# Graph network on one core: 16 of every 1,024 gathered rows fetched by SyncE instead of GpSimd

### What is the reference?

```python
f0 = x0 @ Wl1_0 * a * inv8                        # node table, 64 scalars
f1 = einsum('num,uv->nvm', x1, Wl1_1) * a * inv32 # and 32 vectors of 3
e0, e1 = f0[edge_src], f1[edge_src]               # the gather: one row of 160 per edge
h = silu(edge_scalars @ Wfc1); w = h @ Wfc2       # 192 weights per edge
mid0 = w0 * e0 * sh0
mid1 = w3 * einsum('eum,em->eu', e1, sh1)
mid2 = w1 * e0 * sh1
mid3 = w2 * e1 * sh0
# segment sums of the four over edge_dst, a product, a residual, a layernorm
```

### What does the change do?

The last of the eight tiles of a half body is gathered with 112 rows. The other 16 rows are fetched by SyncE: it loads 16 indices to one partition (`row_at`), reads them into registers, eight at a time, and starts one transfer of one row (640 bytes) at each register's address. ScalarE and VectorE wait for a further semaphore (`s_row`) in every second step.

```diff
+ROWS = 16
+RREGS = 8
...
+        row_at = sb("row_at", [1, 2, ROWS], i32)
...
+            at_regs = [sp.alloc_register(f"sp_row{j}") for j in range(RREGS)]
+
+            def rows_of(l, b, half):
+
+                B = NB * l + b
+                sp.wait_ge(s_ftab, 16 * NG * (l + 1))
+                sp.wait_ge(s_rowat[half], 16 * (B + 1))
+                sp.sem_inc(s_rowgo, 1)
+                for j in range(0, ROWS, RREGS):
+                    sp.load(at_regs, row_at[0:1, half, j:j + RREGS])
+                    for i, reg in enumerate(at_regs):
+                        at = sp.snap(reg, min_val=0, max_val=N - 1)
+                        p = P - ROWS + j + i
+                        sp.dma_start(e_src[p:p + 1, 2 * half + 1, U - 1, :], ftab[ds(at, 1), :]).then_inc(s_row[half], 16)
+
             def load_half(l, b, half, first):
                 B = NB * l + b
+                sp.dma_start(row_at[0:1, half, :], src_rows[0:1, ds((b * 2 + half) * ROWS, ROWS)]).then_inc(s_rowat[half], 16)
...
             def layer_loads(l):
+                for half in range(2):
+                    rows_of(l, 0, half)
                 with sp.Fori(1, NB) as b:
                     for half in range(2):
                         load_es(l, b, half, False)
                         load_half(l, b, half, False)
+                        rows_of(l, b, half)
...
-                        pool.indirect_dma_start(out=e_src[:, q, u, :], out_offset=None, in_=ftab,
-                                                in_offset=bass.IndirectOffsetOnAxis(ap=idx[:, half, k:k + 1], axis=0)
+                        r = slice(0, P - ROWS if k == 2 * U - 1 else P)
+                        pool.indirect_dma_start(out=e_src[r, q, u, :], out_offset=None, in_=ftab,
+                                                in_offset=bass.IndirectOffsetOnAxis(ap=idx[r, half, k:k + 1], axis=0)
...
                     act.wait_ge(s_gath[q], 64 * (B + 1))
+                    if k == 1:
+                        act.wait_ge(s_row[half], 16 * ROWS * (B + 1))
...
                 vec.wait_ge(s_gath[q], 64 * (B + 1))
+                if q % 2 == 1:
+                    vec.wait_ge(s_row[q // 2], 16 * ROWS * (B + 1))
```

More of the change, by code:

```diff
@@ L73, in odd_groups, with gnn @@
     return sum(len(tiles_of(g)) > 1 for g in range(n))
-def gnn(nc, x_nodes, x_ta, x_tb, src_t, sh_t, es0_t, es1_t, dst_t, dst_rows, attr, wts0, wts1, ftab, out):
+def gnn(nc, x_nodes, x_ta, x_tb, src_t, src_rows, sh_t, es0_t, es1_t, dst_t, dst_rows, attr, wts0, wts1, ftab, out):
     fp32, i32 = mybir.dt.float32, mybir.dt.int32
@@ L193, in gnn @@
         s_gath = [sem(f"s_gath{k}") for k in range(4)]
+        s_rowat = [sem(f"s_rowat{k}") for k in range(2)]
+        s_row = [sem(f"s_row{k}") for k in range(2)]
+        s_rowgo = sem("s_rowgo")
         s_go = sem("s_go")
@@ L1034 @@
     src_t = by_tile(np.pad(src, (0, pad)))
+    src_rows = np.pad(src, (0, pad)).reshape(NS // 2, 2 * SE)[:, 2 * SE - ROWS:].reshape(1, -1)
     sh_t = by_tile(np.pad(np.asarray(edge_attr_4), ((0, pad), (0, 0))))
@@ L1071 @@
     arrays, args = {}, []
-    for name, a in (("x_nodes", x_m), ("x_ta", x_ta), ("x_tb", x_tb), ("src_t", src_t), ("sh_t", sh_t), ("es0_t", radial(edge_attr_16)),
+    for name, a in (("x_nodes", x_m), ("x_ta", x_ta), ("x_tb", x_tb), ("src_t", src_t), ("src_rows", src_rows), ("sh_t", sh_t), ("es0_t", radial(edge_attr_16)),
                     ("es1_t", radial(edge_attr_8)), ("dst_t", dst_t), ("dst_rows", dst_rows),
```

### Where does the old version spend its time?

The page is one execution under the profiler, slowest core; times in us unless marked ns, Lnnn a source line. Parts: engine busy times, 40 slices in busy tenths (PEclk is TensorE's granted clock), DMA queues, the critical chain, the costliest instruction groups (busy, mean ns, idle before and its releaser), DMA issues.

```text
span 2151.6 us, 56976 instructions
## 1 busy us (share of the span) xinstructions
PE 1915.4 (89%) x17391; PEld 1624.6 (76%) x17392; DVE 1677.2 (78%) x4501; ACT 1488.4 (69%) x5259; POOL 1510.8 (70%) x1593
## 2 busy tenths in 40 slices
PE   8998998998898988988888988988989889899886
PEld 6787777777777777777767877777777777777776
DVE  4788888888888888887637888888888888888875
ACT  2687777777777777776446877777777777777764
POOL 4677777777777777777146777777777777777761
PEclk9999999999999999999959999999999999999999
DMA  6233333333333333333122333333333333333321
GB/s 176 63 75 75 74 75 74 74 75 74 74 75 74 75 74 74 75 74 73 24 56 66 75 75 74 74 75 74 74 75 74 75 74 74 75 74 75 74 66 38
DMA packets 162663, 158.02 MB, mean 73 GB/s; under 512 B 85603, under 2 KB 136216, under 8 KB 162618
## 3 DMA queue, kind: packets, MB, share of 16 engines
q0 software_dynamic: 75264, 128.55, 24.9%
q1 hardware_dynamic: 87130, 28.40, 5.6%
q10 hardware_dynamic: 224, 0.47, 0.1%
HBM read 151.19 MB, written 6.10 MB: 73 GB/s over the span
## 4 chain that ended last, share of the span: by engine, by line
issue 21%; DVE 20%; POOL 20%; PE 18%; DMA 15%; ACT 3%; DVEq 2%; POOLq 1%; ACTq 0%; SPq 0%
POOL e_src L360 20%; DMA e_src<-ftab,idx 14%; PE PS L867 9%; DVE msg L692 3%; PE PS L859 3%; DVE hot L594 3%; DVE t L665 3%; PE PS L910 2%; PE PS L850 2%; DVE p L689 2%; DVE msg L699 2%; DVE hT L649 2%; DVE msg L691 1%; DVE msg L696 1%; ACT e_sh L405 1%
## 5 line engine op out<-in xcount | busy, mean ns | idle before, releaser
L360 POOL DMA_INDIRECT e_src<-ftab,idx x1568 | 1483.1, 946 | 543.0 <-issue 467.9
L867 PEld LDWEIGHTS PS<-hot,msg 128*97 128x97 f32 x12544 | 1135.0, 169 | 302.0 <-issue 168.9
L867 PE MATMUL PS<-hot,msg 128*97 128x97 f32 x12544 | 1194.8, 254 | 158.9 <-ACT msg L412 81.5
L412 ACT ACTIVATE msg<-p,sh 128x64 f32<-128x64 f32 x3136 | 790.7, 335 | 410.2 <-DVE p L689 409.8
L405 ACT ACTIVATE e_sh<-e_src,sh 128x160 f32<-128x160 f32 x1568 | 539.8, 417 | 6.2 <-DMA e_src<-ftab,idx 1.0
L657 DVE TENSOR_TENSOR em<-e_src,PS 128x384 f32<-128x384 f32 x392 | 216.8, 553 | 278.9 <-DMA e_src<-ftab,idx 278.2
L859 PE MATMUL PS<-w_sb,hT 64*128 64x192 f32 x3136 | 370.1, 352 | 35.5 <-DVE hT L649 17.2
L859 PEld LDWEIGHTS PS<-w_sb,hT 64*128 64x128 f32 x3136 | 253.4, 188 | 81.2 <-DVE hT L649 33.3
L850 PE MATMUL PS<-es,w_sb 32*128 32x256 f32 x784 | 277.0, 433 | 2.3 <-issue 1.8
L389 ACT ACTIVATE sig<-PS 128x256 f32<-128x256 f32 x392 | 145.1, 370 | 153.9 <-PE PS L850 153.9
L665 DVE TENSOR_REDUCE t<-em 128x128 f32<-128x384 f32 x392 | 229.6, 586 | 0.0
(11 more groups left out here) (104 smaller groups left out, 412.7 us busy)
## 6 DMA issues: line engine op xcount, KB each, us to landing
e_src<-ftab,idx POOLq DMA_INDIRECT x1568
es<-es_t SPq DMA_DIRECT2D x196, 64.0 KB
ftab<-FT SPq DMA_DIRECT2D x12, 320.0 KB, 3.0
idx<-src_t SPq DMA_DIRECT2D x196, 4.0 KB
sh<-sh_t SPq DMA_DIRECT2D x196, 16.0 KB
XY<-x_nodes SPq DMA_DIRECT2D x1, 2000.0 KB, 14.0
nodes_out<-XY SPq DMA_DIRECT2D x6, 320.0 KB
x_a<-x_ta SPq DMA_DIRECT2D x6, 256.0 KB, 7.2
```

Of the source, the lines that this page charges most:

```text
L360: pool.indirect_dma_start(out=e_src[:, q, u, :], out_offset=None, in_=ftab, in_offset=bass.IndirectOffsetOnAxis(ap=idx[:, half, k:k + 1], ...
L412: ins = act.activation(msg[:, k, u, 1 + m, 0:S0], p1[:, k, u, :], ACT.Copy, scale=sh[:, half, k * U + u, 1 + m:2 + m])
L867: ins = pe.matmul(s_ps(k)[:, c, 0:width], msg[:, k, u, c, :], onehot[:, u, :], start=(u == 0), stop=(u == U - 1))
```

### How fast was the old version?

| | |
|---|---|
| median of 3 runs | 2154.05 us (2151.8 to 2154.65) |
| profiled execution: time / span | 2153.41 us / 2151.6 us |
| TensorE busy | 1915.4 us (89%) |
| VectorE busy | 1677.2 us (78%) |
| GpSimd busy | 1510.8 us (70%) |
| ScalarE busy | 1488.4 us (69%) |
| chain of waits, largest parts | issue 21%, DVE 20%, POOL 20%, PE 18%, DMA 15% |
| software queue (the gathers) | 75264 packets, 128.55 MB, 24.9% of 16 engines |
| SyncE's queue | 87130 packets, 28.40 MB, 5.6% |

### Faster or slower?

Change in run time: +11.2%.

| | before | after |
|---|---|---|
| median | 2154.35 us (4 runs) | 2398.52 us (2391.21 to 2401.97, 4 runs) |
| ratio, with its 95% interval | | 1.1123 (1.1086 to 1.116): slower |
| profiled execution: time / span | 2153.41 / 2151.6 us | 2399.65 / 2397.8 us |
| TensorE clock granted, mean share | 0.972 | 0.932 |

The chain of waits of the page before, then the page after: the chain of waits, and the costliest groups (busy, mean ns | idle before, releaser), which answer to the earlier trace rows.

A forecast was written before the change was run, and what follows sets the result against it. The prediction took GpSimd's issue of the gathers to bound the edge stage. Shorter gathers would save 12 us, less 1 to 2 us for further waits and layer starts, with SyncE's added work hidden: 2143 us, range 2131 to 2158.

The forecast's parts named there:

- The bound of the kernel before: Edge stage: GpSimd's issue of 1568 gathers, 1.24 us each, makes 1951 of 2151.6 us; a shorter gather shows one for one.
- The cost of the rows on SyncE: SyncE, per half body: 0.25 us a row, 4 us for 16 rows, perhaps 1.5 us more for register and index loads.
- The way to a slower time: SyncE sets the pace: 16 rows take 10.6 us, some 13 us per half body, 2740 us; anything slower had chance 0.16.
- That the rows fit in between two loads: SyncE's queue: rows can start with the `sh` load (509.66) and fit in before `idx` follows at 514.83.
- The gain on GpSimd: Last gather of each half body, 112 rows for 128: half its time by rows, 59 ns x 196 = 12 us saved.
- the starts of the layers and the further waits: Start of each layer and the added waits: 1 to 2 us, taken off the 12 us gain.

### Why was the prediction wrong?

**Main cause.** The kernel got 244 us slower because SyncE, not GpSimd, now sets the pace of the edge stage: its instructions take 11.23 us per half body (1,024 edges, eight gathers), and GpSimd's eight gathers take 10.00. 194 of the 196 half bodies (all but the first two) x 1.23 us = 239 us of the 244. Three runs show that it is SyncE's instruction time and not the transfers. With the same number of transfers at fixed addresses, so that only the register loads and address computations were gone, the kernel took 2162 us. With one register load in place of two, at 10.95 us, it took 2345 us. With 24 rows in place of 16 it took 3210 us, and SyncE's half body was 15.53 us: next to nothing shows below 10 us, and above it about every microsecond does.

**How SyncE holds the rest up.** Through the load of the indices (`idx`), which it issues once per half body and which GpSimd needs for its first gather. That gather starts 2.5 to 2.9 us after the issue of `idx` in the changed kernel; in the kernel before it started 8.45 us after it, so the indices had long been there. The trace names VectorE at this wait (`msg`, the product that frees a buffer of gathered rows), but the one that the gather needs had ended 11 us earlier; with 24 rows, at the same distance from `idx`, the trace names `idx`. The prediction did not speak of this path. The rows themselves were not late: VectorE took up a step that holds them 1.62 us after its last gather had ended, against 1.65 before the change. Only with 24 rows did this distance grow, to 2.41 us.

**The bound of the kernel before** (GpSimd's gathers, some 1.24 us each, next to nothing else): right. Eight gathers start every 10.00 us. That a shorter half body of gathers shows up in the end held too: with gathers of eight sizes, 0.17 us shorter per half body (34 us in all), the kernel was 29 us faster.

**The cost of the rows on SyncE** was the step that failed. The prediction took 0.25 us for the register work and the issue of a row together, so 4 us for sixteen, and 1.5 us for two register loads and the load of the sixteen indices; with the 1.16 us of SyncE's own three loads that adds up to 6.7 us, well below 10. In one half body at mid-layer it was 11.18 us. A row took 0.42 us, and sixteen with the step to the next half body 6.85. The issue itself was within the bound that the row of a 128-row load had set (0.23 against 0.34 us), but the address and a move take 0.07 us more, and the gaps between the instructions 0.12. The two register loads cost 0.88 and 0.96 us with their gaps, and the four ordinary loads with their address computations and waits 2.49. Only durations had been added up; the gaps between SyncE's instructions, a quarter of its chain (issue 24.7% between 500 and 530 us), had been left out, and register loads had been put too low.

**The way to a slower time** that the prediction named as the strongest, SyncE setting the pace, is what happened, with a size that was too large: 13 us per half body and 2740 us, from issues of the kernel's start (0.58 us), where 11.23 us and 2398.5 us were measured. All slower times together had a chance of 0.16. Between 6.7 and 13 us the threshold of 10 lay in the middle, so the rows did not bear out so small a chance.

**That the rows fit in between two loads** of SyncE (behind `sh`, ahead of the next `idx`) failed with it: from the start of the `sh` load to the last row SyncE needs 9.1 us, where 5.2 us lay between `sh` and `idx` before. So `idx` came late.

**The gain on GpSimd** (12 us) also was mis-sized. Half of a gather's 946 ns was taken to go by rows, 59 ns saved per half body. With the shorter gather alone, and nothing on SyncE, the time was 2154.5 us against 2155.5 (ratio 0.9989, 0.9974 to 1.0004), and the pair of the short gather and the next one took 2.497 us in place of 2.501, so 4 ns. Gathers of 16 to 128 rows took 0.86 to 0.99 us: nearly all of a gather is a fixed time. So even with SyncE at no cost there was less than 1 us to gain.

**What was not settled.** The kernel with fixed addresses stayed 0.27% slower than the one before. Its gathers kept the pace of 10.00 us in mid-layer; in the profiled executions they fell 4.9 us behind within the first ten half bodies and 1.3 us more in the second layer. The prediction had set down 1 to 2 us for the starts of the layers and the further waits together. Which part of the starts it is was not tried.

The Trainium skill (page "DMA: Bandwidth & Descriptors", section "Issuing engines are not separate DMA queues") says that the time of a sequencer to start a transfer is usually small beside the transfer. For one transfer the trace agrees: `idx` (4 KB) keeps SyncE for 0.36 us and lands 1.7 us after its issue. For many small ones the sum counts: 0.42 us of SyncE per row, sixteen times in a half body, one after the other, come to 6.7 us.

### What carries over to other kernels?

Before work is moved to an idle engine, add up that engine's whole loop from start to start, with the register and address instructions and the gaps, and compare it with the loop of the engine that sets the pace; a sum that comes near it is no small risk, since past that point all of it shows. Before a transfer is shortened to relieve its issuer, find out how much of its issue goes by size: here a gather of 16 rows cost 0.87 us and one of 128 rows 0.95, and with a third of the rows left out the kernel was 1.4% faster; fewer gathers were not tried. A run that keeps the transfers and drops the addressing tells sequencer time from transfer time at once. And where a trace names an engine as what ended a wait, look up when the work waited for was done: here it had been done for 11 us, and another wait of the same instruction stream, for a load, was the one that counted.

### What did the runs show of the hardware?

- A one-row transfer (640 bytes) keeps SyncE for 0.23 us at a register's address and for 0.25 at a fixed one (medians), a 128-row load of 4 KB for 0.34 to 0.36. With a register's address a row took 0.42 us from start to start, with a fixed one 0.29.
- A load of 8 registers took SyncE 0.76 us (0.69 and 0.79 in one half body), one of 16 registers 1.14 us (medians). From these two an estimate: about 0.05 us per register on top of some 0.4.
- A gather of 120 rows took 0.99 us and the full one behind it 0.98, both longer than a full one among full ones (0.95). With 104 rows it was 0.99 too. 112, 96, 64, 32 and 16 rows took 0.93, 0.92, 0.90, 0.86 and 0.87 us.
- The Trainium skill (page "DMA: Bandwidth & Descriptors", section "Why a DMA increments its semaphore by 16 and not by 1") says that a transfer, but for an exception with some direct copies, runs on the largest number of engines up to 16 that divides the slowest dimension of both sides. The slow sizes, 120 and 104, are those that 16 does not divide; on how many engines each gather ran was not looked at, and that this makes them slow is not shown.
- The mean granted clock of TensorE fell from 0.972 of full speed to 0.932 after the change and to 0.828 with 24 rows, while TensorE's busy share fell from 89% to 84% and 73%. SyncE's pace accounts for 239 of the 244 us and TensorE has 8% of the chain of waits, so the lower clock is no main part of the loss.
